# An int-mask factorization kernel: loads of 60 KB a partition into a double buffer, three-chunk masks, and a last part laid out by batch tiles

### What is the reference?

```python
# x0: int32 [1024, 12500], values 0 or 1;  W: float32 [12500, 16]
m = (x0 > 0).astype(W.dtype)
s = m @ W
q = m @ jnp.sum(W * W, axis=-1)
return 0.5 * (jnp.sum(s * s, axis=-1) - q)
```

### What was edited?

Loads are now of 15 chunks (60 KB a partition) into one of two buffers, five of them, then one of 14; a buffer is loaded again when all its masks are made. Masks are made three chunks at a time (3072 columns). The mask buffer has room for 15 chunks. The last 8 chunks are laid out in memory by batch tiles, as tiles 0 to 3, tiles 4 and 5, tile 6 and tile 7, each with all its 8 chunks, and come in seven loads. Tiles 0 to 3 are closed (summed, squared, added) between the second and the third of these seven, the other four tiles at the end. Loops are written out, except TensorE's over the five full loads.

```diff
-GROUP = 4
-SLOTS = 4
+TAIL = 8
+MAIN = CHUNKS - TAIL
+HALF = 15
+GROUP = 3
+GROUPS = HALF // GROUP
+TURNS = MAIN // HALF
+LAST = MAIN - TURNS * HALF
+TILE_GROUPS = [(0, 4), (4, 2), (6, 1), (7, 1)]
+PIECES = [(0, 0, 4), (0, 4, 4), (1, 0, 8), (2, 0, 8), (3, 0, 4), (3, 4, 2), (3, 6, 2)]
...
+        x_half = [sb(f"x_half{h}", [P, HALF * BATCH], I32) for h in range(2)]
+        masks = sb("masks", [P, HALF * BATCH], BF16)
...
+        def piece_place(n):
+            g, c, k = PIECES[n]
+            j, tiles = TILE_GROUPS[g]
+            return (j * TAIL + c * tiles) * P, k * tiles * P
...
+            for b in range(TURNS):
+                if b >= 2:
+                    sp.wait_ge(mask_ready, (b - 1) * GROUPS)
+                at = b * HALF * BATCH
+                sp.dma_start(x_half[b % 2][:, :], x[:, at:at + HALF * BATCH]).then_inc(half_loaded[b % 2], 16)
+            sp.wait_ge(mask_ready, (TURNS - 1) * GROUPS)
+            at = TURNS * HALF * BATCH
+            sp.dma_start(x_half[TURNS % 2][:, 0:LAST * BATCH],
+                         x[:, at:at + LAST * BATCH]).then_inc(half_loaded[TURNS % 2], 16)
+            sp.wait_ge(mask_ready, TURNS * GROUPS)
+            for n in range(len(PIECES)):
+                a, size = piece_place(n)
+                at = MAIN * BATCH + a
+                sp.dma_start(x_half[(TURNS + 1) % 2][:, a:a + size], x[:, at:at + size]).then_inc(piece_loaded[n], 16)
...
+            for b in range(TURNS + 1):
+                dve.wait_ge(half_loaded[b % 2], (b // 2 + 1) * 16)
+                size = (HALF if b < TURNS else LAST) * BATCH
+                for g in range(GROUPS):
+                    if b >= 1:
+                        dve.wait_ge(mask_used, (b - 1) * GROUPS + g + 1)
+                    a, e = g * GROUP * BATCH, min((g + 1) * GROUP * BATCH, size)
+                    make_mask(masks[:, a:e], x_half[b % 2][:, a:e]).then_inc(mask_ready, 1)
...
+            tail_mask(0)
+            tail_mask(1)
+            dve.wait_ge(acc_done, 1)
+            close(0, 4, 0)
+            for n in range(2, len(PIECES)):
+                tail_mask(n)
+            dve.wait_ge(acc_done, 2)
+            close(4, 4, 3)
...
+            tail_products(0)
+            tail_products(1).then_inc(acc_done, 1)
+            for n in range(2, len(PIECES)):
+                last = tail_products(n)
+            last.then_inc(acc_done, 1)
```

More of the change, by code:

```diff
@@ L12 @@
 from contextlib import ExitStack
+import numpy as np
 import concourse.bass as bass
@@ L23, with build @@
 P = 128
-GROUP = 4
-SLOTS = 4
-ROUND = GROUP * SLOTS
+BATCH = 1024
+TILES = BATCH // P
 PARTS = 3
-def build(nc: bass.Bass, xT: bass.AP, W: bass.AP, out: bass.AP):
-    FIELDS, BATCH = xT.shape
-    FACTORS = W.shape[1]
+CHUNKS = 97
+TAIL = 8
[7 more added lines that the diff above has]
+PIECES = [(0, 0, 4), (0, 4, 4), (1, 0, 8), (2, 0, 8), (3, 0, 4), (3, 4, 2), (3, 6, 2)]
+def build(nc: bass.Bass, x: bass.AP, x_left: bass.AP, W: bass.AP, out: bass.AP):
+    FIELDS, FACTORS = W.shape
     COLS = FACTORS + 1
-    TILES = BATCH // P
-    CHUNKS = FIELDS // P
-    REST = FIELDS - CHUNKS * P
     WHOLE = CHUNKS * P
[L39 to L43, removed]
+    REST = FIELDS - WHOLE
+    MAIN_GROUPS = TURNS * GROUPS + (LAST + GROUP - 1) // GROUP
+    assert 0 < REST < P and 0 < LAST < HALF and GROUPS * GROUP == HALF
     w_rows = W[0:WHOLE, :].rearrange("(p c) f -> p c f", c=CHUNKS)
-    PIECES = [(0, 2), (2, 1), (3, 1)]
-    BATCH_PARTS = [(0, TILES // 2), (TILES // 2, TILES // 4), (TILES * 3 // 4, TILES // 4)]
     with ExitStack() as ctx:
@@ L57, in sem @@
             return ctx.enter_context(nc.semaphore(name))
-        x_ring = sb("x_ring", [P, SLOTS, GROUP, BATCH], I32)
-        x_edge = sb("x_edge", [P, BATCH], I32)
-        masks = sb("masks", [P, SLOTS, GROUP, BATCH], BF16)
+        x_half = [sb(f"x_half{h}", [P, HALF * BATCH], I32) for h in range(2)]
+        x_rest = sb("x_rest", [P, BATCH], I32)
+        masks = sb("masks", [P, HALF * BATCH], BF16)
         mask_rest = sb("mask_rest", [P, BATCH], BF16)
@@ L77, in build @@
         w_squared = sem("w_squared")
-        x_loaded = [sem(f"x_loaded{s}") for s in range(SLOTS)]
+        rest_loaded = sem("rest_loaded")
+        half_loaded = [sem(f"half_loaded{h}") for h in range(2)]
         piece_loaded = [sem(f"piece_loaded{n}") for n in range(len(PIECES))]
-        rest_loaded = sem("rest_loaded")
-        last_loaded = [sem(f"last_loaded{n}") for n in range(len(BATCH_PARTS))]
         prep_done = sem("prep_done")
+        rest_ready = sem("rest_ready")
         mask_ready = sem("mask_ready")
-        group_used = sem("group_used")
+        mask_used = sem("mask_used")
         acc_done = sem("acc_done")
@@ L89, in build @@
         PREP_STEPS = 10
-        CLOSE_STEPS = len(BATCH_PARTS) + 2
-        def masks_up_to(chunk):
-            return chunk + 2
+        CLOSE_STEPS = 6
+        def piece_place(n):
+            g, c, k = PIECES[n]
+            j, tiles = TILE_GROUPS[g]
+            return (j * TAIL + c * tiles) * P, k * tiles * P
         block = ctx.enter_context(nc.Block())
@@ L101, in _ @@
             sp.dma_start(w[:, 0:CHUNKS, :], w_rows).then_inc(w_loaded, 16)
[L102 to L122, removed]
@@ L124, in _ @@
-            for n, (j, k) in enumerate(BATCH_PARTS):
-                sp.dma_start(x_edge[:, j * P:(j + k) * P],
-                             x_rows[:, CHUNKS - 1, j * P:(j + k) * P]).then_inc(last_loaded[n], 16)
+            sp.dma_start(x_rest[0:REST, :], x_left).then_inc(rest_loaded, 16)
+            for b in range(TURNS):
[3 more added lines that the diff above has]
+                sp.dma_start(x_half[b % 2][:, :], x[:, at:at + HALF * BATCH]).then_inc(half_loaded[b % 2], 16)
@@ L175, in make_mask @@
             def make_mask(dst, src):
[L176 to L180, removed]
+                return nc.vector.tensor_scalar(dst, src, 0.0, None, ALU.is_gt)
             dve.wait_ge(rest_loaded, 16)
[L183 to L199, removed]
@@ L200, in _ @@
-            for n, (a, k) in enumerate(PIECES):
-                dve.wait_ge(piece_loaded[n], 16)
[L202 to L211, removed]
+            make_mask(mask_rest[0:REST, :], x_rest[0:REST, :]).then_inc(rest_ready, 1)
@@ new lines, in _, with tail_mask @@
+            for b in range(TURNS + 1):
[6 more added lines that the diff above has]
+                    make_mask(masks[:, a:e], x_half[b % 2][:, a:e]).then_inc(mask_ready, 1)
+            def tail_mask(n):
+                a, size = piece_place(n)
+                dve.wait_ge(piece_loaded[n], 16)
+                dve.wait_ge(mask_used, TURNS * GROUPS + (a + size - 1) // (GROUP * BATCH) + 1)
+                make_mask(masks[:, a:a + size], x_half[(TURNS + 1) % 2][:, a:a + size]).then_inc(mask_ready, 1)
@@ L212, in _, with close @@
+            def close(j, k, steps):
                 nc.vector.tensor_reduce(
@@ L215, in _ @@
                     AX_X, ALU.add).then_inc(close_done, 1)
[L216 to L222, removed]
+                dve.wait_ge(close_done, steps + 1)
@@ new lines, in close @@
+                half = sums[:, j:j + k, 0:FACTORS]
+                nc.vector.scalar_tensor_tensor(out=half, in0=half, scalar=0.5, in1=half, op0=ALU.mult,
+                                               op1=ALU.mult).then_inc(close_done, 1)
+                dve.wait_ge(close_done, steps + 2)
+                nc.vector.tensor_reduce(y[:, j:j + k], sums[:, j:j + k, :], AX_X, ALU.add).then_inc(close_done, 1)
+            tail_mask(0)
+            tail_mask(1)
+            dve.wait_ge(acc_done, 1)
@@ L224, in _, with product @@
+            close(0, 4, 0)
[3 more added lines that the diff above has]
+            close(4, 4, 3)
         @block.tensor
         def _(pe):
[L226 to L231, removed]
+            def product(j, mask, weights, start=False, stop=False):
+                return nc.tensor.matmul(acc[:, j, 0:PARTS * COLS], mask, weights,
+                                        start=start, stop=stop, skip_group_check=True)
@@ L233, in weights_of @@
             def weights_of(chunk):
                 return wq_parts[:, bass.ds(chunk, 1), :, :].rearrange("p c t f -> p (c t f)")
-            pe.wait_ge(prep_done, PREP_STEPS)
[L237 to L242, removed]
-                    for c in range(GROUP):
[L244 to L258, removed]
+            def chunk_products(n, chunk):
+                for j in range(TILES):
+                    a = n * BATCH + j * P
+                    last = product(j, masks[:, a:a + P], weights_of(chunk))
+                return last
@@ new lines, in _ @@
+            pe.wait_ge(prep_done, PREP_STEPS)
+            pe.wait_ge(rest_ready, 1)
+            for j in range(TILES):
+                product(j, mask_rest[0:REST, j * P:(j + 1) * P],
+                        wq_parts[0:REST, CHUNKS, :, :].rearrange("p t f -> p (t f)"), start=True)
+            with pe.Fori(0, TURNS, 1) as turn:
+                for g in range(GROUPS):
```

(43 more changed lines are left out.)

### What does the profiler show before the change?

The page is one execution under the profiler, slowest core; times in us unless marked ns, Lnnn a source line. Parts: engine busy times, 40 slices in busy tenths (PEclk is TensorE's granted clock), DMA queues, the critical chain, the costliest instruction groups (busy, mean ns, idle before and its releaser), DMA issues.

```text
span 130.3 us, 2013 instructions
## 1 busy us (share of the span) xinstructions
PE 51.7 (40%) x784; PEld 38.4 (29%) x784; DVE 74.1 (57%) x115; POOL 3.9 (3%) x6
## 2 busy tenths in 40 slices
PE   0000038860623623623623624623624624624671
PEld 0000036640422422422422412422413412412450
DVE  0399999770752752752752752752742752742984
POOL 0280000000000000000000000000000000000000
DMA  4999999999999999999999999999999999999930
GB/s 111 387 428 408 448 433 408 438 443 397 433 443 413 433 443 413 433 438 418 433 438 418 418 448 423 413 443 428 418 443 428 413 443 433 413 430 408 391 142 1
DMA packets 4663, 52.05 MB, mean 400 GB/s; under 512 B 736, under 2 KB 992, under 8 KB 1588
## 3 DMA queue, kind: packets, MB, share of 16 engines
q1 hardware_dynamic: 4562, 52.00, 95.2%
q10 hardware_dynamic: 98, 0.01, 0.1%
HBM read 52.00 MB, written 0.00 MB: 399 GB/s over the span
## 4 chain that ended last, share of the span: by engine, by line
DMA 83%; DVE 10%; SPq 3%; issue 2%; DVEq 0%
DMA x_ring<-xT_dram 83%; DVE masks L176 9%; SPq L104 1%; SPq L121 1%; DVE sums L212 1%; DVEq L188 0%; SPq L102 0%; SPq L101 0%; DVE sums L218 0%; SPq L111 0%; DVE y L222 0%; DVEq L197 0%
## 5 line engine op out<-in xcount | busy, mean ns | idle before, releaser
L176 DVE TENSOR_SCALAR masks<-x_ring 128x1024 bf16<-128x1024 int32 x96 | 59.9, 688 | 48.4 <-DMA x_ring<-xT_dram 48.4
L229 PE MATMUL acc<-wq_parts,masks 128*128 (+1 forms) x776 | 51.2, 222 | 57.6 <-DVE masks L176 52.0
L229 PEld LDWEIGHTS acc<-wq_parts,masks 128*128 128x128 bf16 x776 | 38.0, 119 | 70.8 <-issue 59.0
L229 PE MATMUL acc<-wq_parts,mask_rest 84*128 84x51 bf16 x8 | 0.5, 220 | 18.1 <-DVE mask_rest L176 18.1
L229 PEld LDWEIGHTS acc<-wq_parts,mask_rest 84*128 84x128 bf16 x8 | 0.4, 117 | 18.1 <-DVE wq_parts L173 18.1
L156 DVE TENSOR_TENSOR w_left<-w,wq_parts 128x1568 f32<-128x1568 f32 x1 | 4.3, 4266 | 0.0
L154 DVE CAST wq_parts<-w 128x1568 bf16<-128x1568 f32 x1 | 1.0, 979 | 5.5 <-DMA w<-W_dram 5.5
L142 POOL TENSOR_TENSOR w_sq<-w 128x1568 f32<-128x1568 f32 x1 | 3.6, 3587 | 4.7 <-DMA w<-W_dram 4.7
L160 DVE TENSOR_TENSOR wq_parts<-w_left,wq_parts 128x1568 bf16<-128x1568 f32 x1 | 1.8, 1794 | 0.0
L163 DVE TENSOR_REDUCE q<-w_sq 128x98 f32<-128x1568 f32 x1 | 1.8, 1777 | 0.0
L158 DVE CAST wq_parts<-w_left 128x1568 bf16<-128x1568 f32 x1 | 1.0, 978 | 0.0
(11 more groups left out here) (4 smaller groups left out, 0.4 us busy)
## 6 DMA issues: line engine op xcount, KB each, us to landing
x_ring<-xT_dram SPq DMA_DIRECT2D x23, 2048.0 KB, 16.8
x_ring<-xT_dram SPq DMA_DIRECT2D x1, 1024.0 KB, 14.6
x_ring<-xT_dram SPq DMA_DIRECT2D x2, 512.0 KB, 15.9
w<-W_dram SPq DMA_DIRECT2D x1, 776.0 KB
x_edge<-xT_dram SPq DMA_DIRECT2D x1, 336.0 KB
x_edge<-xT_dram SPq DMA_DIRECT2D x1, 256.0 KB, 16.5
x_edge<-xT_dram SPq DMA_DIRECT2D x2, 128.0 KB, 16.3
w<-W_dram ACTq DMA_DIRECT2D x1, 5.2 KB
```

The source lines that it names most:

```text
L176: nc.vector.tensor_scalar(dst, src, 0.0, None, ALU.is_gt).then_inc(mask_ready, 1)
L229: last = nc.tensor.matmul(acc[:, j, 0:PARTS * COLS], mask[:, j * P:(j + 1) * P], weights, start=start, stop=stop, skip_group_check=True)
```

### How fast was the old version?

| what | us |
| --- | --- |
| median of 3 runs | 132.13 |
| lowest, highest | 132.04, 132.27 |
| span of the profiled execution, first to last instruction | 130.3 |
| busy in it: TensorE matmul | 51.7 |
| busy in it: VectorE | 74.1 |
| DMA from HBM: 52.00 MB, mean 399 GB/s | |

### Did it help?

The kernel now needs 2.1% more time.

| | median us | lowest to highest us |
| --- | --- | --- |
| before | 132.20 | 132.04 to 132.31 |
| changed | 135.06 | 134.87 to 135.11 |

Both medians are of four runs. The change makes the kernel slower by 2.1%: the ratio is 1.0208, 95% interval 1.0195 to 1.0221, or 2.9 us. The forecast was 133.8 us in a range of 131.8 to 135.4.

What follows compares the result with a forecast made beforehand. The prediction took the kernel before to be bound by its input loads. It summed 132.13 + 2.9 (VectorE's later end) - 1.2 (rate) to about 133.8 us, with a range of 131.8 to 135.4.

Steps and rivals of the forecast that it cites:

- That waiting for whole loads costs only at the end: VectorE starting only when all 60 KB have landed hides under the next load in the stream, but not at the end.
- The path of VectorE behind the landing: VectorE's work from the 14-chunk landing to y, estimated at 16.1 us, with y at 131.3 instead of 128.42, 2.9 us later.
- Masks of 14 chunks and two pieces: First terms of VectorE's work after the 14-chunk landing: 7.8 us for the 14 chunks, 2.3 us for two pieces.
- The five last masks: VectorE's five masks after the first close, put at 2.6 us.
- The wait for TensorE: VectorE's wait for 16 products ahead of the first close, put at 1.1 us.
- That the early close lies in VectorE's backlog: The close of tiles 0 to 3, put at 1.0 us, falls in VectorE's backlog and not in idle time.
- the landing of the 14-chunk load: The last large load, ahead of the last 8 chunks, was to land near 115.2 us.
- the tail's 10.2 us: Transfer of the last 8 chunks, 4.19 MB, put at about 10.2 us at 397 to 429 GB/s.
- The gain in rate: Longer rows in the input loads were to give back about 1.2 us, with the engines more likely near their limit.
- The forecast's case for a faster kernel: Fixed row cost holds in full (some 444 GB/s), three-chunk masks save more; landing 3.6 us earlier, 131.4 us; faster 0.14.
- That three-chunk masks help a little: On VectorE, a three-chunk mask was to take some 1.7 us where three single ones took 2.1.
- That TensorE keeps its clock: TensorE was expected to keep its clock, 1.00 throughout before.

### Why the direction was right and the forecast 1.3 us low

**The main cause.** The loss is VectorE's backlog behind one late landing. A load of 14 chunks, 7.3 MB, has one signal, for all of its rows; the last of them ended at 115.30 us and VectorE went on at 115.79 us. It had waited 8.51 us for it, and only then starts on 14 chunks of masks and the 8 of the tail. The tail's transfer, with its bulk in by 124.0 us, is too short to cover that work, and y ends 15.46 us behind the landing. With that load alone issued as five, the kernel took 131.42 us instead of 135.06 us: 3.64 us less, more than the whole loss against before.

**That waiting for whole loads costs only at the end: right.** From 8 to 100 us the 16 engines of the DMA moved 433 GB/s, with 428 before (the bytes of each row spread over its own time in the packet records), though VectorE now starts on a chunk only when all 15 of its load are in.

**The path of VectorE behind the landing, forecast at 16.1 us: too long by 0.6 us, in two of its terms.** Masks of 14 chunks and two pieces, forecast at 7.8 + 2.3, took 10.17 us. There the forecast had some luck: the slope that it used, 688 ns for a mask's first chunk and 524 ns for each more, gives 8.2 us for 14 chunks in five masks and not 7.8; masks that follow each other start sooner than their durations say. The five last masks, forecast at 2.6, took 2.56 us; the end behind them, 1.3, took 1.25 us. The wait for TensorE was put at 1.1 us, and was 0.67 us in the profiled run of the changed kernel and 0.97 us in those of three edits of it with the same order of work, where the 16 products waited for took 0.88 us and not 0.58 us; the early close was put at 1.0 us and took 0.80 us. Together 15.46 us. From the start of one three-chunk mask to the next it was 1.67 us. The Trainium skill, in VectorE: DVE Perf Modes, section on the TRN2 errata, gives an SBUF operation 58 cycles and the elements over the mode's factor at 0.96 GHz; with a factor of 2 that makes an estimate of 1.66 us for 3072 elements, and the trace agrees for the spacing, while the single duration is 1755 ns.

**That the early close lies in VectorE's backlog: right.** It was put at 2.1 us, 1.1 of wait and 1.0 of work. With one close at the end instead of two the kernel took 133.50 us, 1.56 us less, though the close at the end grew by 0.36 us.

**The step that failed: the landing of the 14-chunk load.** It was put at 115.2 us, and at about 114.0 us with the gain in rate. VectorE went on from it at 115.79 us. The forecast counted the tail's 10.2 us back from about 125.4 us, the moment at which the mask of the last chunk but one could start. But half a megabyte was queued behind that chunk. The windows of the kernel before show when the stream really ended:

```profile
124.50:125.00 0.50, 0.43 (x9) 0.29 (x9) 0.42 (x1) 0.00 (x0) 1.00 0.64 230
125.00:125.50 0.50, 0.50 (x8) 0.36 (x8) 0.00 (x0) 0.00 (x0) 1.00 0.20 76
125.50:126.00 0.50, 0.01 (x1) 0.00 (x0) 0.50 (x1) 0.00 (x0) 1.00 0.15 53
126.00:126.50 0.50, 0.25 (x6) 0.25 (x7) 0.50 (x2) 0.00 (x0) 1.00 0.09 31
```

The first column is the window in us, and the last two are the share of the 16 engines and the GB/s. Bytes move until about 126.5 us. In the changed kernel they stop at about 125.5 us:

```profile
123.50:124.00 0.50, 0.50 (x14) 0.45 (x12) 0.50 (x2) 0.00 (x0) 1.00 0.31 94
124.00:124.50 0.50, 0.50 (x15) 0.48 (x12) 0.50 (x1) 0.00 (x0) 1.00 0.07 29
124.50:125.00 0.50, 0.22 (x7) 0.12 (x5) 0.50 (x2) 0.00 (x0) 1.00 0.06 20
125.00:125.50 0.50, 0.47 (x16) 0.35 (x14) 0.50 (x1) 0.00 (x0) 1.00 0.05 16
125.50:126.00 0.50, 0.00 (x0) 0.00 (x0) 0.47 (x1) 0.00 (x0) 1.00 0.00 0
```

From the end of the stream to the landing of the 14 chunks it is 9.7 us (125.5 less 115.79). The same 9.7 us back from the old end, 126.5 us, give 116.8 us where the forecast began with 115.2 us. That is 1.6 us of error; a gain of 1.0 us and not 1.2 us adds 0.2 us, the shorter path of VectorE takes off 0.64 us, and 1.2 us remain of the 1.26 us by which the forecast was low. So two errors partly cancelled: the landing was forecast 1.8 us early, and the path behind it 0.6 us long.

**The gain in rate, put at 1.2 us: right in kind and nearly in size, but without a sum behind it.** At 433 GB/s and not 428, the 46.7 MB ahead of the tail take 1.3 us less. The queue of the loads was at work for 124.0 us before (95.2% of 130.3 us, 4562 packets) and for 121.9 us after (91.6% of 133.1 us, 2258 packets), and the stream ended 1.0 us earlier. The length of the rows does it: with rows of 12 KB instead of 60 KB in the five large loads, and the last large load divided into five in both, the kernel took 133.15 us instead of 131.42 us. The forecast's case for a faster kernel needed 444 GB/s. That figure, a fixed cost taken from 397 GB/s on short rows and 429 on long ones, was an overestimate, and it came from a window misread: the 397 GB/s were put down to rows of 4 and 8 KB, but the rows that start in that window, 121.5 to 124 us of the kernel before, are 177 of 4 KB, 91 of 2 KB, 32 of 1 KB and only four of 8 KB. Rows of 8 KB take 315 ns each, which is 416 GB/s over 16 engines. The Trainium skill, in DMA: Bandwidth & Descriptors, section on where 436 GB/s comes from, puts the ceiling of the 16 ports at 435.2 GB/s, and has the side of HBM bind loads from there at about 358 GB/s. The trace agrees with the first, with 433 GB/s on rows of 60 KB, and exceeds the second, with one core at work.

**That three-chunk masks help a little: right, and by less than it was put.** With the masks of the large loads made chunk by chunk again the kernel took 135.72 us, 0.66 us more. The forecast had 1.7 us for a mask of three chunks where three single ones took 2.1, which would be 1.9 us over 14 chunks. The 2.1 us are three durations of 688 ns; back to back, single masks start 0.60 us apart.

**That TensorE keeps its clock: missed at the end of one run, at no cost.** In the profiled run of the changed kernel the granted clock was 1.00 (2.4 GHz) up to 127 us, through idle times of over 8 us, 0.94 from 127 to 128 us and 0.50 (1.2 GHz) from 128 us on. TensorE had been idle from 126.6 us, when its products for the early close were done. The last 32 products began at 128.7 us and took 1.61 us at 0.50, as they did in the profiles of the four edits, whose clock was 1.00 throughout (1.60 to 1.61 us). The other three runs of the changed kernel had a mean of 1.00.

What stays open is why the 16 products ahead of the early close took 0.58 us in one profiled run and 0.88 us in three others, which is the 0.3 us by which the wait for TensorE differs.

### What carries over to other kernels?

Long rows are worth a little in a stream bound by its loads (1.2% here, 433 GB/s for rows of 60 KB and 428 for rows of 16 KB), but the unit of transfer and the unit of waiting should part before the end: work of the next engine starts with a landing, and what that engine owes behind the last large landing must fit under the transfer that is left. Put the sum down for the last two loads, here 22 chunks at some 0.58 us each (12.73 us of masks) against 9.7 us of transfer, and divide the last large load alone: that kernel took 131.42 us, with all loads divided 133.15 us. A close placed early, ahead of a backlog, costs its whole time and its wait, less what it saves at the end (1.56 us here); that it pays where its engine would be idle was not tried.

### What did the runs show of the hardware that was not expected?

**A fixed cost for each row.** A row is what one partition gets from one load, and each row is a packet on one of the 16 engines. In the packet records of the traces a row of 8 KB takes 315 ns on its engine, one of 12 KB 466 ns, of 16 KB 617 ns and of 60 KB 2280 ns. That is a straight line of 27.1 GB/s an engine and 12 ns a row: 421.5 GB/s over 16 engines at 12 KB, 424.9 at 16 KB and 431 at 60 KB. The 12 KB rows are those of the kernel with all large loads divided into five. The Trainium skill, in DMA: Bandwidth & Descriptors, section on the measured bandwidth, finds about 10.5 ns a packet as the floor of a very small transfer, on loads issued from GpSimd; the 12 ns here, on loads issued from SyncE, are of the same size.

**One engine of sixteen is late, by a packet of another queue.** In the windows of the changed kernel above, the share is 0.31, then 0.07, 0.06 and 0.05, and one engine in sixteen is 0.06. In the packet records the last rows, from 124.0 to 125.35 us, follow each other without a gap, as on one engine that works alone. Each load ends in the records with 16 packets of 4 bytes, each right behind a row. In the first load of the changed kernel the last of the 16 comes 0.05 us behind the one before it, in the second load 1.40 us (43.92 and 42.52 us), and in the next four 1.39 to 1.40 us; for the load of 14 chunks these are 115.30 and 113.90 us. So the lag doesn't grow: it arises once, between the ends of the first two loads. There, at 37.92 us, the instruction queue (q8) moved one packet of 16 KB, in 0.97 us, and the row of 60 KB that starts as it ends, at 38.88 us, took 2.77 us instead of 2.27 us. The queues in the window from 37.5 to 38.5 us, with packets, MB and share:

```profile
q1 hardware_dynamic: 3, 0.18, 42.6%
q8 instruction: 1, 0.02, 6.1%
```

In the kernel before, a packet of that kind and size comes at 29.09 us, and the lag is under 0.1 us up to the load that ends at 25.6 us and 1.3 us from the load that ends at 31.85 us on. In the four edits it comes between 31.0 and 39.9 us, and in the next load to end the lag is 0.95 to 1.4 us. The records don't name the engine; that it is one and the same is inferred from the constant lag. By this reading every large load of the changed kernel from the second on waits for that engine, and the last row of the 14-chunk load came 1.4 us behind the others by a packet of 77 us earlier. As both kernels have it, it isn't the cause of the difference between them. No run moves or removes that packet, so what it is worth in the kernel's time is not shown.
